# Expert tables made at the end of the fusion stage on sixteen partitions, and the down weights fetched in two halves

## The chip, the cores and the metric

The kernel runs on one core of one Trainium2 chip. The metric is the time of one execution in microseconds (us) on the device. The engines are TensorE (PE; its weight loads are shown as PEld), VectorE (DVE), ScalarE (ACT), GpSimd (POOL) and SyncE (SP). SP computes nothing here and issues DMAs; ACT and POOL issue some as well.

## The reference, cut to what matters

64 images become 196 patch tokens and a class token each, 77 text tokens go through a small two-layer encoder, and the 274 tokens of a sample go through a causal linear attention with a gate. Then comes a switch layer: each token goes to the one of 16 experts with the largest router value, and each expert takes at most 64 tokens of a sample.

```python
normed = (x * rsqrt(var + EPS)) * ln_w
expert_idx = argmax(softmax(normed @ w_router), -1)      # 16 experts
onehot = one_hot(expert_idx, 16)
keep = onehot * (cumsum(onehot, axis=1) <= 64)           # 64 places of an expert in a sample
h = relu(expert_in @ wi[e])                              # 192 -> 768, "up"
expert_out = h @ wo[e]                                   # 768 -> 192, "down"
next_states = where(routed, combined, normed)
return x + router_prob * next_states
```

All of it is computed in float32.

## The kernel before

The program has three stages, each a block of its own with one instruction stream for each engine, and all engines meet between two blocks: GpSimd gathers the others and releases them (line 636 in the rows, the end of the second block).

1. The text stage (`text_phase`) makes the patch tokens and the text tokens.
2. The fusion stage (`fusion_phase`) goes over the samples in 64 turns, with four more to empty the pipeline. In each, the attention of one sample is computed, the router's choice of an earlier one is counted, and SP stores that sample's rows to `token_rows` in DRAM (`store_rows`) and loads a later sample's image tokens (`load_image`). VectorE keeps in `run` how many tokens each expert has, on all partitions alike, and gives each token a place in a table in DRAM, `expert_table`, in which each expert has a region of 4,096 places. GpSimd writes the token numbers there with indirect DMAs (line 829).
3. The expert stage (`moe_phase`) works on 153 tiles of 128 table places. For each tile, SP reads the tile's place in the table from `offs_i` into a register and loads the 128 token numbers (`load_ids`, line 1309); GpSimd gathers the rows of these tokens (`gather`, line 1337); ACT reads the tile's expert from `expert_i` and loads that expert's up weights, three tiles ahead (`load_up`, line 1375). PE turns the rows (`turn_x`, lines 1415 and 1416), multiplies them by the up weights (`up`, lines 1427 and 1433) and, after a relu by ACT and DVE, by the down weights (`down`, line 1444); GpSimd scatters the result to the output (line 1345). PE's order is written out: up of tile 1, turn of tile 2, down of tile 0, up of tile 2 and so on.

The down weights of all 16 experts, `wo`, 9216 KB, stay in SBUF through the expert stage. SP fetches them with one DMA at the stage's start, behind three small loads (lines 1298 to 1301) and ahead of the first token numbers, on the same queue.

`expert_i` and `offs_i` are made by VectorE at the same place, out of `run` (lines 1472 to 1504). Everything there lies on one partition: the counts of the 16 experts in a row, their running sum by a product with a 16x16 triangle, and a comparison of 153 tile numbers with 16 sums, which is four passes over 2,448 elements (lines 1487 to 1493). SP, ACT and PE each wait for `tiles_ready` behind it, and PE also for `loaded`, the landing of `wo`, before its first instruction of the stage.

Of the kernel before, what the change touches and what calls it, by code (L numbers as in the profile page):

```python
# [8 lines left out]
I32 = mybir.dt.int32  # L9
# [623 lines left out]
def fusion_phase(nc, io, out, txt, ident, image_dram, rows_dram, table_dram, run, sems):  # L633


    with ExitStack() as ctx:
# [16 lines left out]
        minus_half = S.sb("minus_half", [CH, NC_])  # L653
        pad_ids = S.sb("pad_ids", [128, TABLE // 128], I32)
# [48 lines left out]
        kt_turned, kt_ready, st_done, st_ready = S.sem("kt_turned"), S.sem("kt_ready"), S.sem("st_done"), S.sem("st_ready")  # L703
        rows_out = [S.sem("rows_out0"), S.sem("rows_out1")]
# [10 lines left out]
        LOADS = 11  # L715
# [12 lines left out]
        @block.sync  # L728
        def _(sp):
            sp.dma_start(posb[:], io["pos_emb"]).then_inc(loaded, 16)  # L730
            sp.dma_start(bias[:], io["tok_bias"]).then_inc(loaded, 16)
            for t, n in ((wq, "a_wq"), (wk, "a_wk"), (wv, "a_wv"), (wg, "a_wg")):
                sp.dma_start(t[:], io[n]).then_inc(loaded, 16)
            sp.dma_start(wo[:], io["a_wo"].rearrange("(k p) n -> p k n", p=128)).then_inc(loaded, 16)
            sp.dma_start(wr[:], io["w_router"]).then_inc(loaded, 16)
            sp.dma_start(lnw[:], io["ln_w"].partition_broadcast(CH)).then_inc(loaded, 16)
            sp.dma_start(mask[:], io["mask"]).then_inc(loaded, 16)
            sp.dma_start(rank[:], io["rank"]).then_inc(loaded, 16)
            sp.wait_ge(made, MADE)
            sp.dma_start(table_dram.rearrange("(p n) o -> p (n o)", p=128), pad_ids[:]).then_inc(filled, 16)  # L740

            def load_image(b, p2):

                if not isinstance(b, int) or b >= 2:
                    sp.wait_ge(h_ready, b)
                    carry(sp, passed_sp)
                for n in range(2):
                    sp.dma_start(image[1 - n:1 - n + IMG // 2, p2, n, :], image_v[ds(b, 1), n, :, :].rearrange("b t n -> (b t) n")).then_inc(image_in[p2], 16)

            def store_rows(b, q):  # L750
                sp.wait_ge(ob_ready, b + 1)
# [152 lines left out]
        def _(pe):  # L904
# [182 lines left out]
            turns(pe, turn)  # L1087

        @block.vector
        def _(dve):  # L1090
# [157 lines left out]
            ch.settle()  # L1248


def moe_phase(nc, io, out, ident, rows_dram, table_dram, run, sems):

    with ExitStack() as ctx:
        S = Scope(nc, ctx, "m")
        S.sem = lambda name: sems.sem(f"m_{name}")
        wo = S.sb("wo", [128, EXP, FC, D])
        cnt = S.sb("cnt", [1, EXP])
        cnt_i, nt_i = S.sb("cnt_i", [1, EXP], I32), S.sb("nt_i", [1, EXP], I32)
        nt = S.sb("nt", [1, EXP])
        below = S.sb("below", [1, EXP, EXP])  # L1260
        upto = S.sb("upto", [1, EXP, EXP])
        ends = S.sb("ends", [1, EXP])
        rank = S.sb("rank", [1, EXP])
        tnum = S.sb("tnum", [1, TILES])
        past = S.sb("past", [1, TILES, EXP])
        start = S.sb("start", [1, TILES])
        expert = S.sb("expert", [1, TILES])
        expert_i, offs_i = S.sb("expert_i", [1, TILES], I32), S.sb("offs_i", [1, TILES], I32)
        offs = S.sb("offs", [1, TILES])
# [15 lines left out]
        loaded, small, made, tiles_ready = S.sem("loaded"), S.sem("small"), S.sem("made"), S.sem("tiles_ready")  # L1285
# [4 lines left out]
        (x_turned, xa_ready, xr_ready, up_done, hT_lo, hT_hi, y_done, finished, chain, passed_sp, passed_pool) = (S.sem(n) for n in (  # L1290
            "x_turned", "xa_ready", "xr_ready", "up_done", "hT_lo", "hT_hi", "y_done", "finished", "chain", "passed_sp", "passed_pool"))
# [5 lines left out]
        def _(sp):  # L1297
            sp.dma_start(below[:], io["below"]).then_inc(small, 16)
            sp.dma_start(tnum[:], io["tnum"]).then_inc(small, 16)
            sp.dma_start(rank[:], io["rank"][0:1, 0, :]).then_inc(small, 16)  # L1300
            sp.dma_start(wo[:], io["wo"]).then_inc(loaded, 16)
            sp.wait_ge(tiles_ready, 1)

# [7 lines left out]
            for p in range(AHEAD + 1):  # L1311
                load_ids(p, p, None)
            for p in range(NB):
# [55 lines left out]
        def _(act):  # L1369
            act.wait_ge(tiles_ready, 1)  # L1370
# [38 lines left out]
        def _(pe):  # L1409
            pe.wait_ge(loaded, 16)  # L1410
            pe.wait_ge(tiles_ready, 1)
# [25 lines left out]
            def down(t, par):  # L1437
# [32 lines left out]
        def _(dve):  # L1470
            ch = Chain(dve, chain)
            dve.wait_ge(small, 48)
            ch.step(dve.scalar_tensor_tensor(out=cnt[:], in0=rank[:], scalar=float(REGION), in1=run[0:1, :], op0=ALU.mult, op1=ALU.add))
            ch.settle()
            ch.step(dve.tensor_scalar(cnt_i[:], cnt[:], float(1 - REGION * EXP + TILE - 1), None, ALU.add))  # L1475
            ch.settle()
            ch.step(dve.tensor_scalar(nt_i[:], cnt_i[:], TILE.bit_length() - 1, None, ALU.arith_shift_right))
            ch.settle()
            ch.step(dve.tensor_copy(nt[:], nt_i[:]))
            ch.settle()  # L1480
            ch.step(dve.tensor_tensor(upto[:], below[:], nt[:].unsqueeze(1).to_broadcast([1, EXP, EXP]), ALU.mult))
            ch.settle()
            ch.step(dve.tensor_reduce(out=ends[:], in_=upto[:], axis=AX.X, op=ALU.add))
            ch.settle()

            w = [1, TILES, EXP]
            ch.step(dve.tensor_tensor(past[:], tnum[:].unsqueeze(2).to_broadcast(w), ends[:].unsqueeze(1).to_broadcast(w), ALU.is_ge))  # L1487
            ch.settle()
            ch.step(dve.tensor_reduce(out=expert[:], in_=past[:], axis=AX.X, op=ALU.add))  # L1489
            ch.settle()  # L1490
            ch.step(dve.tensor_tensor(past[:], past[:], nt[:].unsqueeze(1).to_broadcast(w), ALU.mult))  # L1491
            ch.settle()
            ch.step(dve.tensor_reduce(out=start[:], in_=past[:], axis=AX.X, op=ALU.add))  # L1493
            ch.settle()
            ch.step(dve.tensor_tensor(start[:], tnum[:], start[:], ALU.subtract))
            ch.settle()
            ch.step(dve.tensor_scalar(start[:], start[:], float(TILE), None, ALU.mult))
            ch.settle()
            ch.step(dve.scalar_tensor_tensor(out=offs[:], in0=expert[:], scalar=float(REGION), in1=start[:], op0=ALU.mult, op1=ALU.add))
            ch.settle()  # L1500
            dve.tensor_scalar(offs_i[:], offs[:], float(EXP * REGION), None, ALU.min)
            ch.step(dve.tensor_scalar(expert_i[:], expert[:], float(EXP - 1), None, ALU.min))
            ch.settle()
            dve.sem_inc(tiles_ready, 1)
# [41 lines left out]
def build(nc, io, out):  # L1546
    with ExitStack() as ctx:
# [5 lines left out]
        run = S.sb("run", [CH, EXP])  # L1553
        made = S.sem("made")
# [8 lines left out]
        with ExitStack() as texts:  # L1563
            txt = Scope(nc, texts, "g").sb("txt", [TXT, BATCH, D])
            text_phase(nc, io, txt, ident, image_dram, S)
            fusion_phase(nc, io, out, txt, ident, image_dram, rows_dram, table_dram, run, S)
        moe_phase(nc, io, out, ident, rows_dram, table_dram, run, S)


def layout(inputs):  # L1570
# [59 lines left out]
    r["below"] = np.tril(np.ones((EXP, EXP), f))[None]  # L1630
    r["tnum"] = np.arange(TILES, dtype=f)[None]
# [19 lines left out]
```

## Time and profile before

| | |
|---|---|
| median of 3 runs | 3015.7 us (3015.11 to 3016.75) |
| profiled execution | 3015.01 us, span of the trace 3013.1 us |
| PE busy | 2732.9 us, 91% of the span |
| PEld, DVE, ACT, POOL busy | 77%, 57%, 35%, 46% |
| DMA moved | 249.84 MB, mean 83 GB/s |

The profile's page cuts the span into 40 slices of some 75 us. PE is at nine tenths and more in nearly all slices of the second half; the one exception is slice 30, from about 2185 to 2260 us, with two tenths. It is the place where the fusion stage ends and the expert stage begins, and the rows below are mostly from there. A busy matmul on PE is one that is in flight, so a busy PE isn't one at its best rate. Times of rows count from the span's start.

### The profile page before, as it was taken

How to read it: one execution, taken by the hardware profiler on the slowest of the kernel's cores; microseconds unless marked ns; L12 is line 12 of the kernel's file. 1: busy time of each engine (PE TensorE's matmuls, PEld its weight loads, DVE VectorE, ACT ScalarE, POOL GpSimd, SP SyncE). 2: the span in 40 equal slices, each digit the busy share in tenths (PEclk: the TensorE clock that was granted, in tenths of full speed). 3: DMA queues.
4: the chain of work that ended last, by engine and by line, in shares of the span. 5: the costliest groups of instructions: out<-in, count | busy, mean ns of one | idle time of the engine just before them, and what ended most of it. 6: DMA issues, size and time to landing. Idle time of an engine off the chain costs nothing. (4 is left out here: it accounts for less than half of the span.)

```text
span 3013.1 us, 84969 instructions
## 1 busy us (share of the span) xinstructions
PE 2732.9 (91%) x31030; PEld 2324.9 (77%) x31031; DVE 1729.8 (57%) x4832; ACT 1052.8 (35%) x2759; POOL 1393.5 (46%) x2080
## 2 busy tenths in 40 slices
PE   8998887888796999999999999999929999999998
PEld 8997775677544777777777877777728988889888
DVE  2107886687652777777777777777742322223222
ACT  1115554555432444444444444444301111111111
POOL 4403432234302566666666666666634444444443
PEclk9999999999876999999999999999959999999999
DMA  7870000000001111111111111111145655555553
GB/s 228 263 217 1 0 0 1 2 0 0 1 0 37 33 44 43 43 44 43 41 37 43 43 44 43 43 44 44 37 161 181 197 174 175 176 182 194 177 174 107
DMA packets 148144, 249.84 MB, mean 83 GB/s; under 512 B 47151, under 2 KB 111662, under 8 KB 147624
## 3 DMA queue, kind: packets, MB, share of 16 engines
q1 hardware_dynamic: 86168, 101.61, 11.5%
q10 hardware_dynamic: 35360, 99.89, 10.5%
q0 software_dynamic: 26352, 44.60, 4.3%
q8 instruction: 192, 3.15, 0.5%
q14 instruction: 72, 0.59, 0.1%
HBM read 185.05 MB, written 65.69 MB: 83 GB/s over the span
## 5 line engine op out<-in xcount | busy, mean ns | idle before, releaser
L1345 POOL DMA_INDIRECT out<-m_ob,m_ids x153 | 158.4, 1036 | 384.2 <-DVE m_ob L1521 379.5
L1444 PE MATMUL m_y<-m_wo,m_hidT 128*128 x1836 | 324.0, 327 | 0.7 <-DVE m_ob L1521 0.7
L1444 PEld LDWEIGHTS m_y<-m_wo,m_hidT 128*128 128x128 f32 x1836 | 294.9, 191 | 1.1 <-issue 1.0
L1427 PE MATMUL m_u<-m_xa,m_wi 128*128 128x128 f32 x1836 | 239.4, 282 | 32.4 <-issue 30.9
L1509 DVE TENSOR_SCALAR m_hidT<-m_u 128x384 f32<-128x384 f32 x153 | 85.4, 558 | 318.9 <-PE m_u L1433 318.9
L1427 PEld LDWEIGHTS m_u<-m_xa,m_wi 128*128 128x128 f32 x1836 | 232.9, 198 | 34.7 <-issue 34.7
L1379 ACT ACTIVATE m_hidT<-m_u 128x384 f32<-128x384 f32 x153 | 75.0, 490 | 515.5 <-PE m_u L1433 515.5
L829 POOL DMA_INDIRECT expert_table<-f_tid_i,f_slot x192 | 193.5, 1008 | 58.6 <-issue 53.4
L838 POOL TENSOR_SCALAR f_ob<-f_rt 99x192 f32<-99x192 f32 x192 | 155.2, 818 | 92.0 <-DVE f_rt L1235 91.9
L977 PE MATMUL f_quad<-f_wv,f_xT 128*99 128x256 f32 (+1 forms) x768 | 196.8, 391 | 0.0
L560 DVE TENSOR_REDUCE t_top<-t_scores 77x12 f32<-77x924 f32 x128 | 138.8, 1085 | 95.0 <-PE t_scores L432 95.0
L1337 POOL DMA_INDIRECT m_rows<-token_rows,m_ids x153 | 155.0, 1013 | 77.6 <-issue 50.4
L815 POOL TENSOR_TENSOR f_rs<-f_ve,f_minus_half 99x3 f32<-99x3 f32 x64 | 55.1, 861 | 280.8 <-DVE f_ve L1180 280.8
L1521 DVE SCALAR_TENSOR_TENSOR m_ob<-m_y,m_rows 128x192 f32<-128x192 f32 x153 | 64.0, 418 | 197.2 <-PE m_y L1444 197.2
L863 ACT ACTIVATE f_e<-f_quad 128x274 f32<-128x274 f32 x256 | 103.2, 403 | 197.8 <-PE f_quad L968 197.8
L569 DVE RECIPROCAL t_inv<-t_k_bank 128x77 f32<-128x77 f32 (+1 forms) x128 | 112.5, 879 | 87.5 <-PE t_k_bank L451 87.0
L1015 PE MATMUL f_quad<-f_va,f_at 128*99 128x65 f32 x1536 | 150.0, 255 | 0.0
L977 PE MATMUL f_quad<-f_wg,f_xT 128*99 128x192 f32 (+1 forms) x768 | 146.6, 331 | 0.0
L1433 PE MATMUL m_u<-m_xr,m_wi 64*128 64x128 f32 x1836 | 146.1, 293 | 0.0
L562 DVE TENSOR_TENSOR t_lowered<-t_scores,t_top 77x924 f32<-77x924 f32 x128 | 142.9, 1116 | 4.4
L1015 PEld LDWEIGHTS f_quad<-f_va,f_at 128*99 128x99 f32 x1536 | 141.1, 169 | 4.4
L977 PEld LDWEIGHTS f_quad<-f_wv,f_xT 128*99 128x99 f32 (+1 forms) x768 | 116.0, 164 | 36.3 <-issue 16.5
(246 smaller groups left out, 6822.7 us busy)
## 6 DMA issues: line engine op xcount, KB each, us to landing
m_wi<-in_wi ACTq DMA_DIRECT2D x153, 576.0 KB
t_patches<-in_patches SPq DMA_DIRECT2D x49, 768.0 KB, 5.4
token_rows<-f_rt SPq DMA_DIRECT2D x64, 150.0 KB
token_rows<-f_rt SPq DMA_DIRECT2D x64, 148.5 KB
image_rows<-t_image ACTq DMA_DIRECT2D x49, 192.0 KB, 5.5
f_image<-image_rows SPq DMA_DIRECT2D x128, 73.5 KB
m_wo<-in_wo SPq DMA_DIRECT2D x1, 9216.0 KB, 25.8
token_rows<-f_rt SPq DMA_DIRECT2D x64, 116.7 KB
```

The costliest lines, as they stand in the source:

```text
L560: dve.tensor_reduce(out=top[:, par, :, :], in_=s, axis=AX.X, op=ALU.max).then_inc(topped, 1)
L562: dve.tensor_tensor(lowered[:, par, :, :, :], s, top[:, par, :, :].unsqueeze(3).to_broadcast(wide), ALU.subtract).then_inc(lower_done, 1)
L569: dve.reciprocal(inv[:, par:1 + 2 * par, :], d_ps[:, par:1 + 2 * par, :]).then_inc(inverted, 1)
L829: pool.indirect_dma_start(out=table_dram, out_offset=bass.IndirectOffsetOnAxis(ap=slot[rows, p2, n:n + 1], axis=0), in_=tid_i[rows, p2, n: ...
L838: mm = pool.tensor_scalar(ob[:, q, n, :], rt[:, q, n, 0:D], rt[:, q, n, 2 * D:2 * D + 1], None, ALU.mult)
L977: return pe.matmul(B[3 + bank][0:CH, col:col + width], xT[rows, p2, level, C_OFF[cc]:C_OFF[cc] + CH], w[rows, level, :], start=start, stop ...
L1015: mm = pe.matmul(to(n, g, r), at[:, 2 * g + r, C_OFF[n]:C_OFF[n] + CH], va[:, p2, n, 2 * g + r, :], start=False, stop=True, skip_group_che ...
L1337: pool.indirect_dma_start(out=g[:, p, :], out_offset=None, in_=rows_dram, in_offset=bass.IndirectOffsetOnAxis(ap=idt[:, p:p + 1], axis=0), ...
L1345: pool.indirect_dma_start(out=out.rearrange("b t n -> (b t) n"), out_offset=bass.IndirectOffsetOnAxis(ap=idt[:, p:p + 1], axis=0), in_=ob[ ...
L1427: pe.matmul(ps_u[f // HC][:, c * TILE:(c + 1) * TILE], wi[:, w, f * 128:(f + 1) * 128], xa[:], start=(c == 0), stop=False, skip_group_chec ...
L1433: mm = pe.matmul(ps_u[half][:, c * TILE:(c + 1) * TILE], wi[rows, w, F + c * 128:F + (c + 1) * 128], xr[rows, :], start=False, stop=(c == ...
L1444: mm = pe.matmul(ps_y[:, 0:D], hidT[:, par, f, :], wo[:, ds(e, 1), f, :].rearrange("p e n -> p (e n)"), start=(f == 0), stop=(f == FC - 1))
```

## The change

The arithmetic of the tables moves from the start of the expert stage to the end of the fusion stage, and it is laid out otherwise. The counts of the 16 experts are brought onto 16 partitions (a product with the identity's diagonal and a sum along the row). The running sum is then one small matmul on PE with a part of the attention mask as the triangle, the comparison is one instruction on 16 partitions by 153 tile numbers, and the two sums over the experts are two matmuls whose result has 153 columns. `expert_i` and `offs_i` live outside the stages, and no engine waits for them in the expert stage: the meeting of the engines lies between.

The down weights are held in two tensors. `wo_low`, the first three of the six chunks of each expert, is fetched in the fusion stage with 16 DMAs, one for each expert, in every second turn of SP from turn 16 on; SP's loop is written out for that, and SP waits for all sixteen before it leaves the stage. `wo_high`, the other three chunks, is fetched in the expert stage with one DMA, behind the first six loads of token numbers. PE's wait for it stands ahead of the first `down`.

```diff
-def fusion_phase(nc, io, out, txt, ident, image_dram, rows_dram, table_dram, run, sems):
+def fusion_phase(nc, io, out, txt, ident, image_dram, rows_dram, table_dram, run, wo_low, expert_i, offs_i, sems):
...
-        LOADS = 11
+        LOADS = 12
...
+            sp.dma_start(tnum[:], io["tnum"].partition_broadcast(EXP)).then_inc(loaded, 16)
...
-            for b in range(LAG + 1):
+            for b in range(BATCH + LAG):
                 if b >= LAG:
                     store_rows(b - LAG, (b - LAG) % 2)
-                load_image(b, b % 2)
-            with sp.Fori(0, (BATCH - LAG - 1) // 2) as j:
-                for k in range(2):
-                    store_rows(2 * j + 1 + k, (1 + k) % 2)
-                    load_image(2 * j + LAG + 1 + k, k)
-            for b in range(BATCH - LAG, BATCH):
-                store_rows(b, b % 2)
+                if b < BATCH:
+                    load_image(b, b % 2)
+                if b % 2 == 0 and 16 <= b < 16 + 2 * EXP:
+                    e = b // 2 - 8
+                    sp.dma_start(wo_low[:, e, :, :], io["wo"][:, e, 0:FC // 2, :]).then_inc(wo_in, 16)
+            sp.wait_ge(wo_in, 16 * EXP)
...
             turns(pe, turn)
+            pe.wait_ge(nt_ready, 1)
+            pe.matmul(B[0][0:EXP, 0:1], mask[0:EXP, 0:EXP], one_nt[:, 1:2], start=True, stop=True).then_inc(ends_done, 1)
+            pe.wait_ge(past_ready, 1)
+            pe.matmul(B[1][0:1, 0:TILES], one_nt[:, 0:1], past[:], start=True, stop=True)
+            pe.matmul(B[2][0:1, 0:TILES], one_nt[:, 1:2], past[:], start=True, stop=True).then_inc(tiles_done, 1)
...
             turns(dve, turn)
             ch.settle()
...
+            ch.step(dve.scalar_tensor_tensor(out=cnt[:], in0=rank[0:EXP, 0, :], scalar=float(REGION), in1=run[0:EXP, :], op0=ALU.mult, op1=ALU.add))
+            dve.memset(one_nt[:], 1.0)
+            ch.step(dve.tensor_scalar(rows0[:], tnum[0:1, :], float(TILE), None, ALU.mult))
+            ch.settle()
+            ch.step(dve.tensor_tensor(cnt_diag[:], cnt[:], ident[0:EXP, 0:EXP], ALU.mult))
...
+            ch.step(dve.tensor_scalar(nt_i[:], cnt_i[:], TILE.bit_length() - 1, None, ALU.arith_shift_right))
+            ch.settle()
+            dve.tensor_copy(one_nt[:, 1:2], nt_i[:]).then_inc(nt_ready, 1)
+            dve.wait_ge(ends_done, 1)
+            ch.step(dve.tensor_copy(ends[:], B[0][0:EXP, 0:1]))
+            ch.settle()
+            dve.tensor_scalar(past[:], tnum[:], ends[:, 0:1], None, ALU.is_ge).then_inc(past_ready, 1)
+            dve.wait_ge(tiles_done, 1)
+            ch.step(dve.scalar_tensor_tensor(out=start[:], in0=B[2][0:1, 0:TILES], scalar=-float(TILE), in1=rows0[:], op0=ALU.mult, op1=ALU.add))
+            ch.step(dve.tensor_scalar(expert_i[:], B[1][0:1, 0:TILES], float(EXP - 1), None, ALU.min))
+            ch.settle()
+            ch.step(dve.scalar_tensor_tensor(out=offs[:], in0=B[1][0:1, 0:TILES], scalar=float(REGION), in1=start[:], op0=ALU.mult, op1=ALU.add))
+            ch.settle()
+            ch.step(dve.tensor_scalar(offs_i[:], offs[:], float(EXP * REGION), None, ALU.min))
+            ch.settle()
...
-        wo = S.sb("wo", [128, EXP, FC, D])
...
+        wo_high = S.sb("wo_high", [128, EXP, FC // 2, D])
...
-            sp.dma_start(below[:], io["below"]).then_inc(small, 16)
-            sp.dma_start(tnum[:], io["tnum"]).then_inc(small, 16)
-            sp.dma_start(rank[:], io["rank"][0:1, 0, :]).then_inc(small, 16)
-            sp.dma_start(wo[:], io["wo"]).then_inc(loaded, 16)
-            sp.wait_ge(tiles_ready, 1)
-
...
             for p in range(AHEAD + 1):
                 load_ids(p, p, None)
+            sp.dma_start(wo_high[:], io["wo"][:, :, FC // 2:FC, :]).then_inc(loaded, 16)
...
-            act.wait_ge(tiles_ready, 1)
...
-            pe.wait_ge(loaded, 16)
-            pe.wait_ge(tiles_ready, 1)
...
+                if isinstance(t, int) and t == 0:
+                    pe.wait_ge(loaded, 16)
                 for f in range(FC):
-                    mm = pe.matmul(ps_y[:, 0:D], hidT[:, par, f, :], wo[:, ds(e, 1), f, :].rearrange("p e n -> p (e n)"),
+                    wo = (wo_low, wo_high)[f // HC]
+                    mm = pe.matmul(ps_y[:, 0:D], hidT[:, par, f, :], wo[:, ds(e, 1), f % HC, :].rearrange("p e n -> p (e n)"),
                                    start=(f == 0), stop=(f == FC - 1))
...
+        wo_low = S.sb("wo_low", [128, EXP, FC // 2, D])
+        expert_i, offs_i = S.sb("expert_i", [1, TILES], I32), S.sb("offs_i", [1, TILES], I32)
```

Four views of the order show what this does on SP and on PE. The line numbers after the change differ a little from those of the trace. SP before, from the meeting of the engines on (`m_below`, `m_tnum`, `m_rank` are the small tables, `m_ids` are token numbers, TENSOR_LOAD reads a place into a register):

```order
L1296 UNCONDITIONAL_BRANCH [waits barrier_Pool_Activation_PE_DVE_SP_release]
L1298 DMA m_below<-in_below 1x256
L1299 DMA m_tnum<-in_tnum 1x153
L1300 DMA m_rank<-in_rank 1x16
L1301 DMA m_wo<-in_wo 128x2x9216
L1305 TENSOR_LOAD m_offs_i [waits g_m_tiles_ready]
L1305 ISA x2
L1309 REGISTER_ALU
L1309 DMA m_ids<-expert_table 128x1
```

SP after, the same place; the left-out rows are the loads of token numbers of the next four tiles and most of the sixth:

```order
L1321 UNCONDITIONAL_BRANCH [waits barrier_Pool_Activation_PE_DVE_SP_release]
L1324 TENSOR_LOAD g_offs_i
L1324 ISA x2
L1328 REGISTER_ALU
L1328 DMA m_ids<-expert_table 128x1
...
L1328 DMA m_ids<-expert_table 128x1
L1332 DMA m_wo_high<-in_wo 128x16x576
L1324 TENSOR_LOAD g_offs_i
L1324 ISA x2
L1328 REGISTER_ALU
L1328 DMA m_ids<-expert_table 128x1
```

The three small loads and the wait for `g_m_tiles_ready` are gone, six loads of token numbers stand first, and the fetch of the down weights, now of half their size and in pieces of 576 numbers, stands behind them. PE before, from the meeting of the engines to the first down product (`m_x` turned rows, `m_u` up product, `m_y` down product); the left-out rows are the up products of tiles 0 and 1 and a turn:

```order
L1408 UNCONDITIONAL_BRANCH [waits barrier_Pool_Activation_PE_DVE_SP_release]
L1415 MATMUL m_x<-g_ident,m_rows 128x128 [waits g_m_rows_in0,g_m_tiles_ready,g_m_loaded]
L1416 MATMUL m_x<-g_ident,m_rows 64x128
L1427 MATMUL m_u<-m_xa,m_wi 128x128 [waits g_m_xa_ready,g_m_w_in0]
...
L1415 MATMUL m_x<-g_ident,m_rows 128x128 [waits g_m_rows_in2]
L1416 MATMUL m_x<-g_ident,m_rows 64x128
L1438 TENSOR_LOAD m_expert_i
L1438 ISA x2
L1444 ISA [waits g_m_hT_hi,g_m_hT_lo]
L1444 MATMUL m_y<-m_wo,m_hidT 128x192
```

PE after, the same place:

```order
L1427 UNCONDITIONAL_BRANCH [waits barrier_Pool_Activation_PE_DVE_SP_release]
L1432 MATMUL m_x<-g_ident,m_rows 128x128 [waits g_m_rows_in0]
L1433 MATMUL m_x<-g_ident,m_rows 64x128
L1444 MATMUL m_u<-m_xa,m_wi 128x128 [waits g_m_xa_ready,g_m_w_in0]
...
L1432 MATMUL m_x<-g_ident,m_rows 128x128 [waits g_m_rows_in2]
L1433 MATMUL m_x<-g_ident,m_rows 64x128
L1455 TENSOR_LOAD g_expert_i
L1455 ISA x2
L1464 ISA [waits g_m_loaded,g_m_hT_hi,g_m_hT_lo]
L1464 MATMUL m_y<-g_wo_low,m_hidT 128x192
...
L1464 REGISTER_ALU
L1464 MATMUL m_y<-m_wo_high,m_hidT 128x192
```

The first turn waits for its rows alone, and `g_m_loaded`, the landing of the down weights, is now waited for by the first instruction of the first down product, with the up products of tiles 0 and 1 ahead of it.

## Rows read from the trace of the kernel before

**Rows 1.** Two windows: us, busy us by engine (x), granted clock, DMA share, GB/s.

```profile
975.00:2180.00 1205.00, 1167.29 (x11373) 959.53 (x11374) 928.62 (x3276) 526.89 (x1481) 765.80 (x986) 1.00 0.15 41
...
2298.00:2343.30 45.30, 45.30 (x382) 42.90 (x381) 14.48 (x40) 7.67 (x20) 20.49 (x20) 1.00 0.62 196
```

**Rows 2.** Chain of waits over the boundary: start us, us, step.

```profile
2231.37 0.24 SPq L1298
...
2233.36 1.05 DVE m_cnt_i L1475
...
2235.70 2.71 DVE m_past L1487
...
2247.22 0.32 DVE m_offs L1499
...
2248.03 0.47 SPq L1305
...
2248.99 11.60 DMA m_ids<-expert_table
...
2261.55 3.26 DMA m_rows<-token_rows,m_ids
...
2264.94 0.45 PE m_x L1415
...
2266.06 2.87 PE m_u L1427 x12
...
2274.09 0.98 PE m_y L1444 x6
```

**Rows 3.** Timeline, end of the fusion stage: start us, us, engine, line, operation.

```profile
2215.86 0.15 DVE L1202 TENSOR_TENSOR f_slot<-f_slot,f_over 99x3 int32<-99x3 f32 x1
...
2220.54 0.96 POOL L829 DMA_INDIRECT expert_table<-f_tid_i,f_slot  x1 [0.30 <-issue]
2231.36 3.01 POOL L1328 MEMSET m_rows<- 128x3492 f32 x1 [9.87 <-POOLq L636]
```

**Rows 4.** Timeline of the SP and ACT queues: DMA issues, last stage.

```profile
2248.99 8.90 SPq L1309 DMA_DIRECT2D m_ids<-expert_table  x9
...
2270.51 0.34 ACTq L1375 DMA_DIRECT2D m_wi<-in_wi  x1
...
2274.54 0.34 ACTq L1375 DMA_DIRECT2D m_wi<-in_wi  x1
```

**Rows 5.** DMA issues, KB each, us to landing; then one line's landing times.

```profile
m_wo<-in_wo SPq DMA_DIRECT2D x1, 9216.0 KB, 25.8
...
DMA to landing us min/median/max: 1.9/3.0/12.0
```

**Rows 6.** Windows by transfer rate: last column GB/s, before it the DMA share.

```profile
916.00:918.00 2.00, 0.00 (x0) 0.00 (x0) 0.00 (x0) 0.00 (x0) 2.00 (x4) 0.50 0.97 263
918.00:920.00 2.00, 0.00 (x0) 0.00 (x0) 0.00 (x0) 0.00 (x0) 2.00 (x2) 0.50 0.93 317
...
2244.00:2248.00 4.00, 0.00 (x0) 0.00 (x0) 3.80 (x6) 0.00 (x0) 0.00 (x0) 0.50 1.02 442
2272.00:2900.00 628.00, 597.14 (x4920) 563.76 (x4920) 186.81 (x516) 98.98 (x258) 262.87 (x257) 0.97 0.57 182
```

**Rows 7.** Timeline of PE: twelve up matmuls, at full clock and after idle.

```profile
2425.30 1.50 PE L1427 MATMUL m_u<-m_xa,m_wi 128*128 128x128 f32 x12
...
2439.87 2.90 PE L1427 MATMUL m_u<-m_xa,m_wi 128*128 128x128 f32 x12 [5.35 <-issue]
```

**Rows 8.** Timeline, a fusion turn: VectorE beside GpSimd's scatters.

```profile
2153.16 0.96 DVE L1210 TENSOR_TENSOR f_o<-f_quad,f_rden 99x768 f32<-99x768 f32 x1
2153.96 0.98 POOL L829 DMA_INDIRECT expert_table<-f_tid_i,f_slot  x1 [0.30 <-issue]
```

**Rows 9.** Timeline of the SP queue, fusion stage: image loads, next turn.

```profile
1506.34 0.87 SPq L748 DMA_DIRECT2D f_image<-image_rows  x2
1522.60 0.32 SPq L755 DMA_DIRECT2D token_rows<-f_rt  x1
```

More of the change, by code:

```diff
@@ L653, in fusion_phase @@
         minus_half = S.sb("minus_half", [CH, NC_])
+        tnum = S.sb("tnum", [EXP, TILES])
+        rows0 = S.sb("rows0", [1, TILES])
+        cnt, cnt_diag = S.sb("cnt", [EXP, EXP]), S.sb("cnt_diag", [EXP, EXP])
+        cnt_p, cnt_i, nt_i = S.sb("cnt_p", [EXP, 1]), S.sb("cnt_i", [EXP, 1], I32), S.sb("nt_i", [EXP, 1], I32)
+        one_nt, ends = S.sb("one_nt", [EXP, 2]), S.sb("ends", [EXP, 1])
+        past, start, offs = S.sb("past", [EXP, TILES]), S.sb("start", [1, TILES]), S.sb("offs", [1, TILES])
         pad_ids = S.sb("pad_ids", [128, TABLE // 128], I32)
@@ L703, in fusion_phase @@
         kt_turned, kt_ready, st_done, st_ready = S.sem("kt_turned"), S.sem("kt_ready"), S.sem("st_done"), S.sem("st_ready")
+        nt_ready, ends_done, past_ready, tiles_done = S.sem("nt_ready"), S.sem("ends_done"), S.sem("past_ready"), S.sem("tiles_done")
+        wo_in = S.sem("wo_in")
         rows_out = [S.sem("rows_out0"), S.sem("rows_out1")]
@@ L1248, in _, with moe_phase @@
             ch.settle()
-def moe_phase(nc, io, out, ident, rows_dram, table_dram, run, sems):
+            ch.step(dve.scalar_tensor_tensor(out=cnt[:], in0=rank[0:EXP, 0, :], scalar=float(REGION), in1=run[0:EXP, :], op0=ALU.mult, op1=ALU.add))
[4 more added lines that the diff above has]
+            ch.settle()
+            ch.step(dve.tensor_reduce(out=cnt_p[:], in_=cnt_diag[:], axis=AX.X, op=ALU.add))
+            ch.settle()
+            ch.step(dve.tensor_scalar(cnt_i[:], cnt_p[:], float(1 - REGION * EXP + TILE - 1), None, ALU.add))
+            ch.settle()
[9 more added lines that the diff above has]
+            ch.step(dve.tensor_scalar(expert_i[:], B[1][0:1, 0:TILES], float(EXP - 1), None, ALU.min))
+            ch.settle()
+            ch.step(dve.scalar_tensor_tensor(out=offs[:], in0=B[1][0:1, 0:TILES], scalar=float(REGION), in1=start[:], op0=ALU.mult, op1=ALU.add))
+            ch.settle()
+            ch.step(dve.tensor_scalar(offs_i[:], offs[:], float(EXP * REGION), None, ALU.min))
+            ch.settle()
+def moe_phase(nc, io, out, ident, rows_dram, table_dram, wo_low, expert_i, offs_i, sems):
     with ExitStack() as ctx:
@@ L1255, in moe_phase @@
         S.sem = lambda name: sems.sem(f"m_{name}")
-        wo = S.sb("wo", [128, EXP, FC, D])
[L1257 to L1269, printed above, removed]
+        wo_high = S.sb("wo_high", [128, EXP, FC // 2, D])
         NB = 9
@@ L1284, in moe_phase @@
         HC = FC // 2
-        loaded, small, made, tiles_ready = S.sem("loaded"), S.sem("small"), S.sem("made"), S.sem("tiles_ready")
+        loaded, made = S.sem("loaded"), S.sem("made")
         ids_in = [S.sem(f"ids_in{n}") for n in range(NB)]
@@ L1289, in moe_phase @@
         w_in = [S.sem(f"w_in{n}") for n in range(NW)]
-        (x_turned, xa_ready, xr_ready, up_done, hT_lo, hT_hi, y_done, finished, chain, passed_sp, passed_pool) = (S.sem(n) for n in (
-            "x_turned", "xa_ready", "xr_ready", "up_done", "hT_lo", "hT_hi", "y_done", "finished", "chain", "passed_sp", "passed_pool"))
+        (x_turned, xa_ready, xr_ready, up_done, hT_lo, hT_hi, y_done, finished, passed_sp, passed_pool) = (S.sem(n) for n in (
+            "x_turned", "xa_ready", "xr_ready", "up_done", "hT_lo", "hT_hi", "y_done", "finished", "passed_sp", "passed_pool"))
         block = ctx.enter_context(nc.Block())
@@ L1470, in _ @@
         def _(dve):
[L1471 to L1504, printed above, removed]
             dve.wait_ge(made, 1)
@@ L1565, in build @@
             text_phase(nc, io, txt, ident, image_dram, S)
-            fusion_phase(nc, io, out, txt, ident, image_dram, rows_dram, table_dram, run, S)
-        moe_phase(nc, io, out, ident, rows_dram, table_dram, run, S)
+            fusion_phase(nc, io, out, txt, ident, image_dram, rows_dram, table_dram, run, wo_low, expert_i, offs_i, S)
+        moe_phase(nc, io, out, ident, rows_dram, table_dram, wo_low, expert_i, offs_i, S)
 def layout(inputs):
@@ L1629, in layout @@
     r["rank"] = np.broadcast_to(np.arange(EXP, 0, -1, dtype=f), (CH, NC_, EXP))
-    r["below"] = np.tril(np.ones((EXP, EXP), f))[None]
-    r["tnum"] = np.arange(TILES, dtype=f)[None]
+    r["tnum"] = np.arange(TILES, dtype=f)
     wi, wo = a["L0_ffn_wi"], a["L0_ffn_wo"]
```

## The prediction

> **What bounds the kernel now.** The windows come first [rows 1]. In the fusion stage PE is busy for 1167 of 1205 us, in a stretch of the expert stage for all of 45.30 us, at full clock (2.4 GHz). Between them lies the only long hole, so I read the timeline there [rows 3] and then the chain of waits, which names what PE waits for [rows 2].
>
> VectorE ends the fusion stage at 2216.0 us. GpSimd issues its last scatter at 2220.54 and then nothing for 9.87 us: the engines meet, and the expert stage begins at 2231.36 [rows 3]. From there the chain has four links. SP's small loads, and VectorE's fifteen instructions on one partition, four of them 2.7 us long, take until SP reads the first table entry at 2248.03. The first token numbers, issued at 2248.99, need 11.60 us, where the same load needs 3.0 us in the median [rows 2, 5]: they are queued behind `wo`, 9216 KB, 25.8 us to landing. The gather follows at 2261.55, the first turn at 2264.94, the first down product at 2274.09. From then on a tile follows a tile with PE never idle, but for PE's own stops of some 5 us that the change doesn't touch. So what the change is worth is how much earlier the first down product can start; all that follows is PE's, and PE's instructions are as many as before (each down matmul has one register instruction ahead of it in both orders).
>
> **What is removed.** SP and ACT read the tables as soon as the engines are released. The step from SP's first read to its first issue is 2248.99 - 2248.03 = 0.96 us, so the first token numbers are issued at 2231.37 + 0.96 = 2232.3 in place of 2249.0 [rows 2]. ACT's three loads of up weights start with them, as they did before. Nothing large is ahead of the token numbers now; I take the median of 3.0 us, since up weights are beside it in the median case too. Landing 2235.3; GpSimd's memset (2231.36 + 3.01) is over by then. From that landing on I keep the steps of the old chain: 2261.55 - 2260.59 = 0.96 us to the gather, 2264.94 - 2261.55 = 3.39 us to the turn, 2274.09 - 2264.94 = 9.15 us to the first down product. PE would be ready for it at 2235.3 + 13.5 = **2248.8**, 25.3 us earlier than before. Were the token numbers as late as their longest case, 12.0 us, it would be 2257.8.
>
> **What is added at the end of the fusion stage.** VectorE has fourteen instructions more, PE three. The nearest rows are 0.32 us for one of 153 elements and 1.05 us for the dearest small one; 13 x 0.32 + 1.05 = 5.2 us. A way to PE and back I bound by the first turn, from its start to the up product behind the copy, 2266.06 - 2264.94 = 1.12 us; two of them are 2.2 us [rows 2]. That ends at 2216.0 + 7.4 = 2223.4 at the latest. The cover is GpSimd's scatters and its way to the meeting, which ends at 2231.3, 7.9 us later [rows 3], so I cost it at nothing; without that cover it is up to 7.4 us.
>
> GpSimd's scatters run beside this tail. In a turn, a scatter that starts beside VectorE's 0.96 us product takes 0.98 us, and the last one of all, with VectorE idle, 0.96 us [rows 3, 8]. The Trainium skill (SBUF — State Buffer, "Who interferes with whom") says that a VectorE instruction in a 2-port mode, or with two SBUF inputs against a GpSimd operation that reads SBUF, keeps GpSimd off the shared port pair for its whole length. By that rule the last scatters could lose what VectorE adds beside them; these rows show no such loss, and I keep zero.
>
> **What is added in the fusion turns.** Sixteen pieces of `wo_low`, 295 KB each, one in every second turn. Image loads take SP two issues of 0.87 us together, and the next turn's stores begin 16.3 us after them [rows 9]; one more issue of about 0.4 us fits. The DMA engines are 15% busy there [rows 1]. Cost nothing. If a piece did hold up its turn, it would be by its own transfer, 0.295 MB at 350 GB/s, 0.84 us, 16 times: 13.5 us. The thirteenth load at the stage's start is one of small constants; its price is at most another landing like the shortest, 1.9 us [rows 5], and I take nothing, as GpSimd's memsets stand beside it.
>
> **What the second half of the weights costs.** It is issued behind six loads of token numbers. Nine such loads take SP 8.90 us, so they are (8.90 - 0.33) / 8 = 1.07 us apart [rows 4]; the sixth starts at 2232.3 + 5.35 = 2237.7, and the weights' issue is over at about 2238.5. PE stops at the first down product until they have landed, with up of tile 2 and all else queued behind; DVE's first result and the first scatter wait for PE in turn.
>
> The transfer is 4.72 MB. Beside it run, before the first down product, five gathers of 128 rows of 1,552 bytes (0.99 MB) and two loads of up weights (0.59 MB each): ACT issues them 5.6 and 9.6 us after the first turn, at 2245 and 2249 [rows 2, 4]. Together 6.89 MB.
>
> The rate isn't shown for rows of 2,304 bytes. `wo`, one long run for each partition, moved at 442 GB/s. The nearest rows are the fusion stage's weights, 2,048 bytes for each partition, at 263 and, with the next loads, 317 GB/s [rows 6]. Those are short loads, each with a start of its own; one long load has one start, so I take **350 GB/s**, a little above them. That is 19.7 us behind the shortest landing of 1.9 us: 2238.5 + 1.9 + 19.7 = **2260.1**. At 442 GB/s all of it has landed at 2256.0, at 263 at 2266.6; at 442 with nothing beside it, at 2251.1.
>
> So PE waits for the weights, some 11 us, and not for the table any longer. After the idle time PE runs at the lower of its two levels, 1.2 GHz, for a while: twelve up matmuls took 2.90 us behind a stop of 5.35 us, where they take 1.50 us otherwise [rows 7]. I take 1.4 us for that.
>
> **The sum.** 2274.1 - 2260.1 = 14.0 us earlier, less 1.4 us, is 12.6 us. The profiled execution took 3015.0 us (span 3013.1 and 1.9 us around it), 0.7 us under the median of the runs: 3015.0 - 12.6 = 3002.4 us. By the two rates it is 2998.3 (442) to 3008.9 (263), and 2993.4 with nothing beside the transfer.
>
> **Rivals.**
>
> The weights are hidden. If gathers and up weights hardly delay the transfer, or it starts earlier than I think, PE's wait shrinks to a few us. For it: 442 GB/s is in the trace. Against it: even then the landing at 2251.1 is behind PE's 2248.8. The time is 2993 at the fastest rate seen, 2989.7 (25.3 us) at no wait at all. Chance 0.12.
>
> The weights become the bound and cost more than the chain did. If 2,048 pieces of 2,304 bytes go no faster than the expert stage's usual traffic, 182 GB/s [rows 6], the 6.89 MB take 37.9 us, the landing is at 2278.3 and the time 3015.0 + 4.2 + 1.4 = 3020.6. It decides from 213 GB/s downwards (6.89 MB in the 32.3 us that are left). Against it: in the row of 182 GB/s the DMA engines are 57% busy, so that is what is asked for, not what they can do. Chance 0.05.
>
> The fusion turns get longer by the pieces: 13.5 us, which is all of the gain, 3015.9. For it: they stand in the same in-order queue as stores and image loads. Against it: the slack in rows 9. Chance 0.04.
>
> The tail delays the meeting of the engines. If VectorE's thirteen short instructions each hold up a scatter by their length, 4.2 us, the stage starts that much later: 3006.6. Against it: rows 8. Chance 0.04. This is what the shared port pair of the Trainium skill's page would do here.
>
> **How the numbers follow.** The forecast, a wait for the second half at 263 to 442 GB/s, has 0.75. Hidden 0.12, the tail 0.04: these are faster. The pieces 0.04 and the slow weights 0.05 end around no change, the latter beyond it only under some 177 GB/s. A measurement here can tell about 0.2%, 6 us, from no change, so faster means under 3009.7. Faster 0.88 (of the forecast a little is lost at its slow end, 0.03), same 0.09, slower 0.03. The range from 2993 to 3009 takes in the bounds of the unknown rate and the edge of the hidden case.
>
> **What the profile after would show.** The engines are released at about 2231 us as before, with VectorE's last instruction some 8 us ahead. The first token numbers land 2 to 5 us after their issue at 2232, and the first turn starts at 2239 to 2242. PE has a second idle time, around 11 us, ahead of the first down product, ended by the landing of the second half at 2256 to 2267, and the matmuls behind it at the lower clock level. The fusion stage's window keeps its length. The prediction is wrong if that wait is missing or over 20 us, if the release has moved, or if the steady tiles change their pace.

## The result and the profile after

The changed kernel takes 2961.3 us in the median of four runs (2959.7 to 2962.8), the kernel before 3015.6 us beside it: a ratio of 0.9819, with a 95% interval from 0.9802 to 0.9836. The forecast was 3002.4 us, with a range from 2993 to 3009. The gain is 54 us where 12.6 were expected, so the question is where some 40 us come from that no step of the sum had.

The page first: the kernel after, then the kernel before, each with its count of instructions, TensorE's busy time and the two queues that load instructions (packets, MB, share).

```profile
span 2961.0 us, 83887 instructions
...
PE 2724.2 (92%) x31036; PEld 2316.3 (78%) x31037; DVE 1719.4 (58%) x4831; ACT 1052.7 (36%) x2759; POOL 1393.7 (47%) x2080
...
q8 instruction: 138, 2.26, 0.4%
q14 instruction: 76, 0.62, 0.1%
```

```profile
span 3013.1 us, 84969 instructions
...
PE 2732.9 (91%) x31030; PEld 2324.9 (77%) x31031; DVE 1729.8 (57%) x4832; ACT 1052.8 (35%) x2759; POOL 1393.5 (46%) x2080
...
q8 instruction: 192, 3.15, 0.5%
q14 instruction: 72, 0.59, 0.1%
```

Queue q8 brings TensorE's code (its loads fit TensorE's program, as counted below). It carries 54 loads fewer than before, though TensorE runs six matmuls more, those of the tables.

The windows of after: the fusion stage, the wait for the second half of the weights, and a long stretch of the expert stage (columns as in [rows 1]).

```profile
975.00:2180.00 1205.00, 1167.71 (x11353) 959.40 (x11352) 927.19 (x3271) 527.97 (x1484) 764.43 (x985) 1.00 0.16 45
2239.30:2261.50 22.20, 7.82 (x54) 6.24 (x54) 2.72 (x8) 1.81 (x5) 5.00 (x5) 0.73 0.93 336
2285.00:2900.00 615.00, 615.00 (x5163) 582.13 (x5163) 196.66 (x543) 104.36 (x272) 278.74 (x272) 1.00 0.59 193
```

The first line answers the first of [rows 1]: 1167.7 us busy in place of 1167.3. By the trace, from the end of the text stage to the release of the engines it is 1317.8 us, 1318.2 before, so the fusion stage kept its length. The last answers the long line of [rows 6]: there TensorE was busy for 597 of 628 us at a granted clock of 0.97, here for all 615 of 615 at 1.00. That is where the 40 us are to be looked for.

Windows of one turn of TensorE's loop over 18 tiles, from one way back to the next: two turns of before, then two of after.

```profile
2521.00:2609.40 88.40, 83.31 (x686) 78.61 (x685) 26.06 (x73) 13.80 (x37) 36.90 (x36) 0.98 0.58 178
2609.40:2698.10 88.70, 83.37 (x686) 78.67 (x685) 26.01 (x73) 13.76 (x37) 36.91 (x36) 0.96 0.56 181
```

```profile
2504.30:2585.80 81.50, 81.50 (x686) 77.15 (x685) 26.08 (x73) 13.80 (x37) 36.90 (x36) 1.00 0.61 192
2585.80:2667.30 81.50, 81.50 (x686) 77.15 (x685) 26.08 (x73) 13.80 (x37) 36.88 (x37) 1.00 0.60 196
```

The same 686 matmuls take 81.5 us in place of 88.6. The loop goes back six times; from its first branch to its last, before needs 2432.5 to 2964.1 and after 2422.8 to 2911.9, by the start times in the next rows: 531.6 and 489.1 us, 42.5 us less. They are the rows of the loop's branch itself in the trace (duration in ns, min/median/max), before and after.

```profile
L1459 PEldq COMPARE_BRANCH  x7: 76/3435/3767, 2432.5 to 2964.1; - x7
```

```profile
L1479 PEldq COMPARE_BRANCH  x7: 83/215/232, 2422.8 to 2911.9; - x7
```

The shortest of the seven, 76 and 83 ns, is the last one, which leaves the loop. Here one sees what the word "issue" hid in [rows 7]. A branch that goes back takes 3.4 to 3.8 us before and 0.2 us after. In the record of TensorE's sequencer the first one starts at 2432.49, one single register instruction follows at 2436.26, and the next only at 2439.56: two waits in a row, some 7 us. TensorE had 2.0 us of matmuls in hand, which leaves its stop of 5.35 us, with the slower matmuls behind it. In before, from the first branch to the last, the instruction queue has this row; in after the same stretch has no load on it at all.

```profile
q8 instruction: 54, 0.88, 0.7%
```

54 loads are nine for each of six turns, all of the difference on the page.

The boundary between the stages, by the timelines of VectorE, GpSimd, SP and TensorE of after:

```profile
2223.24 0.23 DVE L1285 TENSOR_SCALAR g_offs_i<-f_offs 1x153 int32<-1x153 f32 x1
...
2222.34 0.96 POOL L837 DMA_INDIRECT expert_table<-f_tid_i,f_slot  x1 [0.30 <-issue]
2232.56 3.01 POOL L1348 MEMSET m_rows<- 128x3492 f32 x1 [9.26 <-POOLq L636]
...
2233.51 5.76 SPq L1328 DMA_DIRECT2D m_ids<-expert_table  x6
2239.31 0.68 SPq L1332 DMA_DIRECT2D m_wo_high<-in_wo  x1
...
2242.17 0.47 PE L1432 MATMUL m_x<-g_ident,m_rows 128*128 128x128 f32 x1 [19.88 <-DMA m_rows<-token_rows,m_ids]
...
2261.68 2.28 PE L1464 MATMUL m_y<-g_wo_low,m_hidT 128*128 x6 [9.78 <-DMA m_wo_high<-in_wo]
2263.76 2.12 PE L1464 MATMUL m_y<-m_wo_high,m_hidT 128*128 x6
```

VectorE's tail ends at 2223.5, nine us ahead of the stage's start at 2232.56. That start is 1.2 us later than in [rows 3]; the text stage, which nothing in the change touches, had already ended 1.6 us later (914.65 us against 913.04). The first turn is at 2242.17, and TensorE then waits 9.78 us for `wo_high`. The first down product starts at 2261.68 in place of 2274.09 [rows 2].

So the difference of the two spans, 52.1 us, divides into 12.4 us up to the first down product and 42.5 us in the loop's ways back. Between the first down product and the first branch after is slower, 161.1 us against 158.4, and that takes 2.7 us back. The first 16 us of that stretch, before and after, show why, by the granted clock, 1.00 and 0.83:

```profile
2274.00:2290.00 16.00, 16.00 (x132) 15.28 (x132) 5.48 (x16) 2.84 (x8) 6.16 (x6) 1.00 0.56 163
```

```profile
2261.60:2277.60 16.00, 15.92 (x112) 15.22 (x112) 3.32 (x9) 1.54 (x4) 4.85 (x5) 0.83 0.35 112
```

### The profile page after: what moved, and what is told of

Its sections match the earlier page's. It is cut to its first block and busy times, and to the rows that moved or that the text cites. A ratio compares the mean times of both kernels' runs of the same rounds, so it can differ in the third digit from the quotient of the medians.

```text
span 2961.0 us, 83887 instructions
## 1 busy us (share of the span) xinstructions
PE 2724.2 (92%) x31036; PEld 2316.3 (78%) x31037; DVE 1719.4 (58%) x4831; ACT 1052.7 (36%) x2759; POOL 1393.7 (47%) x2080
## 5 line engine op out<-in xcount | busy, mean ns | idle before, releaser
L1365 POOL DMA_INDIRECT out<-m_ob,m_ids x153 | 158.4, 1036 | 354.2 <-DVE m_ob L1507 349.1
L1444 PE MATMUL m_u<-m_xa,m_wi 128*128 128x128 f32 x1836 | 231.7, 276 | 0.9 <-ACT m_xa L1402 0.5
L1444 PEld LDWEIGHTS m_u<-m_xa,m_wi 128*128 128x128 f32 x1836 | 226.7, 193 | 1.5 <-issue 1.5
L1464 PE MATMUL m_y<-g_wo_low,m_hidT 128*128 x918 | 175.9, 328 | 10.5 <-DMA m_wo_high<-in_wo 9.8
L1464 PE MATMUL m_y<-m_wo_high,m_hidT 128*128 x918 | 175.2, 327 | 0.0
L1464 PEld LDWEIGHTS m_y<-g_wo_low,m_hidT 128*128 128x128 f32 x918 | 146.4, 191 | 11.2 <-issue 11.0
L1464 PEld LDWEIGHTS m_y<-m_wo_high,m_hidT 128*128 128x128 f32 x918 | 154.3, 191 | 0.0
```

Source lines behind the costliest of these rows:

```text
L1365: pool.indirect_dma_start(out=out.rearrange("b t n -> (b t) n"), out_offset=bass.IndirectOffsetOnAxis(ap=idt[:, p:p + 1], axis=0), in_=ob[ ...
L1444: pe.matmul(ps_u[f // HC][:, c * TILE:(c + 1) * TILE], wi[:, w, f * 128:(f + 1) * 128], xa[:], start=(c == 0), stop=False, skip_group_chec ...
```

## The experiments

The place of a loop in the code is told as follows. TensorE's program has 35,323 instructions before (an fp32 matmul counted as its two weight loads and two matmuls, a turn and a bf16 matmul as one of each, each loop once), and 138 loads of 16,384 bytes bring it, so a load is 256 instructions. The loop has 1,615, the same number before and after. In the built programs it begins 32,971 instructions from the start before and 32,982 after: three matmuls of the tables, twelve instructions, stand ahead of it now, and one wait is gone. From the single register instruction between the two waits I read that before only the loop's first instruction stands in its load, which puts the program's start 52 instructions into one. That is one number fitted to one trace; the moves below test it. Then it lies over 8 loads before (255 + 1,615 = 1,870) and, 11 further on, over 7 after (10 + 1,615 = 1,625). The traces bear out the 11: TensorE's records are 65,547 before and 65,558 after.

**Moving the code alone.** One line, at the start of the fusion stage of the kernel before, where TensorE idles for 23.4 us; two such waits make one instruction. A count of 1 moves the loop by one instruction, 356 by 178, 358 by 179, 400 by 200 and 460 by 230; 490 in the changed kernel make 245.

```diff
         def _(pe):
+            for _ in range(count):
+                pe.wait_ge(made, 1)
             pe.wait_ge(loaded, 16 * LOADS)
             pe.wait_ge(made, MADE)
```

The kernel before, moved by one:

> The kernel before, with one more instruction in TensorE's program (a wait that is already met, at the start of the fusion stage, where TensorE idles for 22 us). Theory A, place of the code: TensorE's code comes in loads of 16,384 bytes, one for every 256 instructions in the trace. The loop over 18 tiles has 1,615 instructions. Before, only its first instruction stands in the load where it begins, so the loop lies over 8 loads, and each of its 6 ways back fetches 9 loads anew and stops; moved by one, it begins with a load and lies over 7, as in the changed kernel. A expects that the six stops (88.6 us a turn in place of 81.5) are gone: 6 x 7.1 = 42.6 us, 2973 us, and TensorE's queue with 138 loads in place of 192. Theory B, form of the code: the stops belong to the one tile `wo` and the six register instructions ahead of its matmuls, which the change made three and three of another kind. Then nothing changes: 3015 us, 192 loads. Theory C, SP's rolled-out loop freed the loading of instructions: again 3015 us.

It takes 2971.4 us (2970.9 to 2972.0), ratio 0.9855 (0.9838 to 0.9871). The page's loads, then the branch, then one turn's window of this kernel:

```profile
q8 instruction: 138, 2.26, 0.4%
```

```profile
L1461 PEldq COMPARE_BRANCH  x7: 76/207/208, 2431.0 to 2919.9; - x7
```

```profile
2512.50:2594.00 81.50, 81.50 (x686) 77.15 (x685) 26.08 (x73) 13.81 (x37) 36.88 (x36) 1.00 0.61 192
```

One instruction that does nothing gives 44 us to the kernel before. The tile `wo`, its register instructions and SP's loop are as before in it, so B and C fall.

The changed kernel, moved so that its loop stands where it stood before:

> The changed kernel with 245 more TensorE instructions at the same place, so that its loop stands in the loads as it does in the kernel before, one instruction ahead of a load's edge. Theory A: the stops come back, 6 x 7.1 us: 2961.3 + 42.6 = 3004 us, 192 loads; what is left against the kernel before, some 12 us, is then the change's own worth. B and C: the loop keeps the form and SP's program that the changed kernel has, so 2961 us and no stops.

It takes 3007.8 us (3004.9 to 3010.2), ratio 0.9976 (0.9966 to 0.9986); the profiled span is 3003.0. The loads on the page are back, and so are, in the branch's row, the 3.8 us:

```profile
q8 instruction: 193, 3.16, 0.5%
```

```profile
L1481 PEldq COMPARE_BRANCH  x7: 79/3758/3958, 2422.4 to 2953.9; - x7
```

With the loop at the same place, the change that was to be judged is worth 0.24%, 8 us, and with both loops at a good place (2971.4 against 2961.3) 10 us. The 8 are rather a lower bound, as the 245 instructions don't fit into the idle time: TensorE idles there for 27.97 us, ended by "issue", where in the changed kernel it is 23.65 us, ended by ScalarE, and the fusion stage is 3.6 us longer (1321.4 us).

The two sides of the edge that the theory names:

> The kernel before with 178 more TensorE instructions at the same place (some 10 to 15 us of waits inside TensorE's 22 us of idle time). Theory A: the loop begins 177 instructions into a load, 177 + 1,615 = 1,792 = 7 x 256, so it just ends with its seventh load: no stops, 2973 us, 139 loads. B and C: 3015 us with the stops.

> One instruction more than the run beside it. Theory A: the last instruction of the loop falls into an eighth load, so the loads come anew in every turn, 9 each, some 193 in all. The stop is smaller than before, since 78 instructions and not one stand ahead of the second load: only the branch's own 3.7 us, of which TensorE had 2.0 us of work in hand, so 2 us and at most 1.4 us of lower clock, six times: 2985 to 2993 us. If the edge is not at this instruction, it is 2973 as beside it. B and C: 3015 us.

2972.1 us (2971.3 to 2973.8) and 2971.8 us (2971.1 to 2972.8), both with 138 loads. The first came as expected but for a load (139 were named), the second not: one instruction in an eighth load does no harm. Either the count of eight was wrong, or the place within the eighth load matters, or the stops come only where the target of the branch is alone in its load. Two more places between 179 and 256:

> The kernel before with 230 more TensorE instructions at the fusion stage's start: the loop begins 229 instructions into a load, so it lies over 8 loads and has 52 of its instructions in the eighth (179 more, with one instruction there, had no stop). Theory A, eight loads are too many: the loads come anew in each of the six turns, 192 or 193 in all, and each way back costs 2 to 3.4 us (the second load has 27 instructions ahead of it), or up to 7.1 if the second is late too: 2985 to 2998 us, at most 3015. Theory A2, the stop comes only where the branch's target is the last instruction of its load: 138 loads and 2972 us.

> As the run beside it, with 200 more: 22 of the loop's instructions stand in the eighth load, 57 in the first. Theory A: the same loads anew, 192 or 193, and 2 to 3.4 us a turn, 2985 to 2993 us; if the eighth load is asked for too late to push out the first, 138 loads and 2972 us. A2: 138 loads, 2972 us.

One run each: 3011.6 us with 230, 2995.0 us with 200. The branch of 230, then of 200, and two turns' windows of 200:

```profile
L1461 PEldq COMPARE_BRANCH  x7: 79/3854/4009, 2431.7 to 2960.7; - x7
```

```profile
L1461 PEldq COMPARE_BRANCH  x7: 76/4728/5043, 2433.3 to 2944.1; - x7
```

```profile
2606.70:2694.50 87.80, 84.20 (x686) 79.35 (x686) 26.17 (x73) 13.80 (x37) 36.89 (x36) 0.96 0.57 183
...
2781.10:2862.60 81.50, 81.50 (x686) 77.15 (x685) 26.09 (x73) 13.81 (x37) 36.89 (x36) 1.00 0.58 194
```

A2 falls: with 27 and 57 instructions in the first load the stops are there. The run of 200 holds both cases, and its own queue tells them apart. Its first four ways back take about 5 us, and the turn of the first window has nine loads; the last two take 0.22 us, and the turn of the last window has none. In the four slow ways two loads start within 1.2 us behind the branch's start, and a third within 1 us behind its end; at the first fast way none had started for 12 us, and none came until the loop was left. So I read that what pushes the loop's first load out is a ninth, asked for when TensorE's sequencer is in the eighth: with one instruction there it isn't asked for in time, with 22 it is by chance, with 52 and 78 always. The other traces agree: the last load ahead of a way back starts 2.9 to 3.2 us ahead of the branch in the kernel before, with 78 instructions in the eighth, and up to 1.2 us ahead with 52; with 22 the first one of the turn starts 0.7 to 1.0 us behind it. The size of a stop was mis-sized too: 230 costs 6.7 us a turn ((3011.6 - 2971.4) / 6), near the 7.1 that were allowed and not the 2 to 3.4 that were thought likely.

The Trainium skill (Runtime: NRT & Kernel Launch, "Instruction fetch mechanics") says that TensorE's instruction memory is a FIFO of 128 KiB, 2,048 instructions, refilled in blocks of 256, and that a taken branch whose target lies outside the current window of two pages has to wait for a fetch of its page. The size agrees with these runs: eight loads, the last of them fetched ahead, fit every place that was tried. The window of two doesn't, and the measurement decides: a branch back over seven loads costs 0.2 us here.

**One half of the change at a time,** each with its loop at a good place (to be held against 2971.4). First the tables made in the fusion stage, but all of the weights fetched behind the token numbers (not in the lines shown: the sixteen pieces in the fusion turns are gone, and TensorE waits for both transfers):

```diff
-            sp.dma_start(wo_high[:], io["wo"][:, :, FC // 2:FC, :]).then_inc(loaded, 16)
+            sp.dma_start(wo_low[:], io["wo"][:, :, 0:FC // 2, :]).then_inc(loaded, 16)
+            sp.dma_start(wo_high[:], io["wo"][:, :, FC // 2:FC, :]).then_inc(loaded, 16)
```

> The changed kernel with all of the down weights fetched behind the token numbers (no pieces in the fusion stage). TensorE's program is as in the changed kernel, so without stops. Theory: the transfer is what the first down product waits for. In the changed kernel 4.72 MB and some 2.2 MB beside it took 22.1 us, 313 GB/s; 11.6 MB take 37 us, so TensorE starts 15 us later: 2976 us, some 5 us over the kernel before without its stops (2971.4). Rival: one long transfer is faster (442 GB/s as `wo` in the kernel before): 26 us, +4 us, 2965 us.

2972.6 us (2970.6 to 2975.8), ratio 0.9861: no gain over 2971.4. The DMA issues (last column us to landing), and TensorE's timeline at the first down product:

```profile
g_wo_low<-in_wo SPq DMA_DIRECT2D x1, 4608.0 KB, 20.7
m_wo_high<-in_wo SPq DMA_DIRECT2D x1, 4608.0 KB, 32.0
```

```profile
2269.76 2.28 PE L1461 MATMUL m_y<-g_wo_low,m_hidT 128*128 x6 [20.79 <-DMA m_wo_high<-in_wo]
```

The bound is the transfer, as expected, at a rate between the two that were named. What the earlier first product gains, the longer stop gives back in clock: the six matmuls take 2.28 us here, 1.14 where TensorE was not stopped (next rows).

Then half of the weights fetched in the fusion stage, the tables as before (not in the lines shown: the pieces in the fusion turns are those of the changed kernel, and one met wait more moves the loop by one):

```diff
-            sp.dma_start(wo[:], io["wo"]).then_inc(loaded, 16)
+            sp.dma_start(wo_high[:], io["wo"][:, :, FC // 2:FC, :]).then_inc(loaded, 16)
             sp.wait_ge(tiles_ready, 1)
```

> The kernel before with the half of the weights fetched in the fusion stage and the other half where all were, ahead of the tables made on one partition; one met wait more in TensorE's program, so that its loop lies over 7 loads (no stops; compare 2971.4 us). Theory: the first token numbers, 11.6 us behind 9.4 MB, wait only for 4.7 MB: they land 6 to 9 us earlier, 2963 to 2965 us. Rival: these 11.6 us aren't the queue behind the weights: 2971 us.

2967.2 us (2966.9 to 2968.3), ratio 0.9840: 4 us gained, where 6 to 8 were expected. The chain of waits (start, us, step), then TensorE's timeline:

```profile
2248.13 4.63 DMA m_ids<-expert_table
2253.68 3.83 DMA m_rows<-token_rows,m_ids
```

```profile
2268.80 1.14 PE L1447 MATMUL m_y<-g_wo_low,m_hidT 128*128 x6
```

The first token numbers need 4.63 us in place of 11.60 [rows 2]. The half of the weights, issued at 2231.36, had landed after 15.0 us, ahead of them, so the longer wait was the queue behind the weights, and the rival falls. From the first turn to the first down product it is 11.2 us here and 9.2 there (the up products of tile 1 take 2.90 us here, as after idle time, and 1.58 there), which is where the rest stayed. Alone the halves are worth 0 and 4 us, together 10: either removes one of two waits that stand side by side.

**Less weight behind the token numbers.** Four of the six slices in the fusion stage (not in the lines shown: the pieces and the down product follow, and the text features keep their place in SBUF):

```diff
-        wo_low = S.sb("wo_low", [128, EXP, FC // 2, D])
+        wo_low = S.sb("wo_low", [128, EXP, 4, D])
...
-        wo_high = S.sb("wo_high", [128, EXP, FC // 2, D])
+        wo_high = S.sb("wo_high", [128, EXP, FC - 4, D])
```

> The changed kernel with four of the six slices of the down weights fetched in the fusion stage (393 KB a piece in place of 295) and two behind the token numbers; the text features keep their place in SBUF to the end, so that it fits. Theory: the first down product waits for what is behind the token numbers. At the 313 GB/s of the changed kernel 3.15 MB and 2.2 MB beside it take 17.1 us, so it starts at 2256.4 and not 2261.7: 2956 us. Rival: the wait is for something else that comes then (the gathers): 2961 us.

2955.0 us (2952.3 to 2957.3), ratio 0.9805 (0.9789 to 0.9821). TensorE's timeline:

```profile
2253.70 1.56 PE L1464 MATMUL m_y<-g_wo_low,m_hidT 128*128 x8 [0.24 <-DVE m_hidT L1495]
```

The first down product starts 2.7 us ahead of the 2256.4 that were expected, as the transfer took 14.9 us and not 17.1, and waits for VectorE and no longer for the weights. And with them behind three loads of token numbers instead of six:

```diff
             for p in range(AHEAD + 1):
                 load_ids(p, p, None)
+                if p == 2:
+                    sp.dma_start(wo_high[:], io["wo"][:, :, 4:FC, :]).then_inc(loaded, 16)
```

> The run beside it with the two slices issued behind the first three loads of token numbers, not behind six: issued 3.2 us earlier, landed near 2253, where TensorE was ready at 2251.2 in the changed kernel: 2953 us. Rival: the token numbers of tiles 3 to 5, now queued behind 3.15 MB, come so late that TensorE waits for their gathers instead: 2956 to 2961 us.

2951.8 us (2949.3 to 2952.3), ratio 0.9790 (0.9774 to 0.9806). It is faster than the kernel before, and than the changed kernel, which did not run beside it, in all of its runs (2949.3 to 2952.3 against 2959.7 to 2962.8). The step over the run before it, 3 us, is not settled: the profiled executions differ by 0.7 us. The DMA issue and TensorE's timeline in this last one:

```profile
m_wo_high<-in_wo SPq DMA_DIRECT2D x1, 3072.0 KB, 15.8
```

```profile
2252.96 0.27 PE L1434 MATMUL m_x<-g_ident,m_rows 128*64 128x128 f32 x1
2253.07 1.47 PE L1465 MATMUL m_y<-g_wo_low,m_hidT 128*128 x8
2254.37 0.81 PE L1465 MATMUL m_y<-m_wo_high,m_hidT 128*128 x4
```

The down product follows the turn without a stop and at full clock, 8.6 us earlier than in the changed kernel. That the wait ahead of the first down product was for the second half of the weights is shown by this.

## Why the prediction was wrong

The step that failed is in its first part: "From then on a tile follows a tile with PE never idle, but for PE's own stops of some 5 us that the change doesn't touch", and behind it "PE's instructions are as many as before". The loop has as many. But the program ahead of it has 11 more, and the stops depend on where the loop stands in the loads. Its price was taken as 0; it is 42.5 us. Neither a rival nor the range had it, though the row was there: [rows 7] shows a stop with no releaser but "issue", and such a stop has a cause that a change of code can move. Had I asked what "issue" was, the count of loads on the page (192 for 138 loads of program), the nine loads in each turn and the branch of 3.7 us would have told that the loop is fetched anew, and the shift by 11 could have been counted from the built programs.

The other steps, in order:

- The release at about 2231: 2232.56; the 1.2 us are older than this stage. The tail of VectorE was to end by 2223.4, and ends at 2223.5, beside GpSimd's scatters, which take 1.04, 0.96 and 0.96 us where the last of before took 0.96, and well ahead of the release. Cost nothing, as said, and the rival of the held-up scatters falls.
- The pieces in the fusion turns: nothing, by the windows above and by `weights_only` and `four_of_six`, which have them too (the latter with larger ones).
- First token numbers: issued at 2233.5, forecast 2232.3. First turn: 2242.17, forecast 2239 to 2242. TensorE was ready for the first down product at 2251.9, forecast 2248.8.
- The weights' wait: the issue at 2239.3 (forecast 2238.5), the landing at 2261.4 (2260.1), TensorE's stop 9.8 us (11). So they were neither hidden nor the slow bound of the other rival. The window of the transfer shows 336 GB/s, where 350 were taken between 263 and 442.
- The first down product 12.4 us earlier than before, forecast 14.0. The lower clock behind the stop takes 2.7 us back, forecast 1.4. Together 9.7 us against 12.6; the experiments with both loops at like places say 10, and 8 with the price of the 245 instructions in it.

So the part of the time that was worked out, the boundary, was over by about 3 us, and the part that was taken as fixed was off by 42.5. Its own list of what would prove it wrong ended with "if the steady tiles change their pace". They did.

## What to carry to other kernels

A stop of TensorE at a loop's way back that the profile puts down to "issue", with instruction loads in every turn, is code that doesn't stay loaded: count the loop's instructions and its place, and move it or make it shorter. Any edit ahead of such a loop, even a wait, can give or take these stops, so a kernel is compared with another only with the loops at like places. And two waits that stand side by side are worth little one by one.

## What the runs showed of the hardware

TensorE's loop of 1,615 instructions over seven loads of 256 turns without any load and with a branch of 0.2 us; with 52 instructions or more in an eighth load each turn has nine loads anew, and a branch of 3.4 to 4.0 us, up to 5.0 with 22. One instruction decides over 44 us of 3016. That the ninth load pushes out the first is read from the loads' times, in the run of 200 above all, and not shown by a run of its own; what else sets the moment at which it is asked for stays open.
